# Three row buffers for the streamed sums of a graph layer, and the edge products and messages of a half chunk taken in pairs between its sub-chunks

## The edit

- `SR` has three buffers in place of two, and three semaphores. The load of a sub-chunk waits until the one three before it is summed. The buffers behind `SR` move; so that they fit, masks and some small tiles get other places (`mask_a`, `cont_b2`, `ca_2`, `e_a2`, `fx_2`, `got_a`, `U`), and DVE copies two masks of 98 columns once.
- In chunks 39 to 51 each engine goes through a *slot*. PE: first sub-chunk, message groups 0 and 1, second sub-chunk, groups 2 and 3, third sub-chunk. ACT: node pieces, first sub-chunk, messages 0 and 1, second, messages 2 and 3, third. DVE: the node scans, two sub-chunks, then names and places (`name_places`), then the third. SP: node rows, a row load, the features, two row loads.
- Part 1 runs in turns of six sub-chunks and four single ones, not in turns of two.

```diff
+ROWS_IN = 3
-        SR = cut(0, 2, JE1, D + 1)
-        at_so = 2 * JE1 * (D + 1)
+        SR = cut(0, ROWS_IN, JE1, D + 1)
+        at_so = ROWS_IN * JE1 * (D + 1)
...
+        def row_buffer(n0):
+            return (n0 - SUBS_A * part_of(n0)) % ROWS_IN
+        def rows_landed(i, per, n0):
+            part = part_of(n0)
+            r = row_buffer(n0)
+            before = len(range(r, SUBS_A, ROWS_IN)) * part
+            return i * (16 * per // ROWS_IN) + 16 * (before + (n0 - SUBS_A * part) // ROWS_IN + 1)
...
-                        b = n0 % 2
-                        sp.wait_ge(scanned, i * (4 * per) + (4 * n0 + 4))
+                        b = row_buffer(n0)
+                        sp.wait_ge(scanned, i * (4 * per) + (4 * (n0 + 4 - ROWS_IN)))
                         sp.dma_start(SR[:, b, 1:JE1].rearrange("p j f -> p (j f)"),
...
+                    def load_slot(i, c0, h, per, n0, subs):
+                        load_nodes(i, c0, h)
+                        if subs:
+                            load_sub(i, per, n0)
+                        load_features(i, c0, h)
+                        for k in range(1, subs):
+                            load_sub(i, per, n0 + k)
...
@@ ScalarE
-                for k in range(NH):
+            def messages(i, c0, h, ks, first=False):
+                if 0 in ks and not first:
                     act.wait_ge(scat[h], i * (16 * JE) + 16 * JE * c0)
+                for k in ks:
...
+            def slot(i, c0, h, per, n0, subs):
+                turn_nodes(i, c0, h)
+                for k in range(subs):
+                    store_sub(i, per, n0 + k, n0 + k + 1 != SUBS_A)
+                    if k < 2:
+                        messages(i, c0, h, (2 * k, 2 * k + 1))
...
@@ TensorE
+                    def slot(i, c0, h, per, n0, subs):
+                        for k in range(subs):
+                            turn_sub(i, per, n0 + k)
+                            if k < 2:
+                                edge_groups(i, c0, h, (2 * k, 2 * k + 1))
...
@@ VectorE
-            dve.sem_inc(scanned, 8)
+            dve.sem_inc(scanned, 12)
...
+            def slot(i, c0, h, per, n0, subs):
+                expand_nodes(i, c0, h)
+                for k in range(subs):
+                    sum_sub(i, per, n0 + k, n0 + k + 1 != SUBS_A)
+                    if k == 1:
+                        name_places(i, c0, h)
...
+                done(dve.tensor_copy(mask_a, ends_f[:, 1, :]))
+                done(dve.tensor_copy(mask[:, :], ends_f[:, 3, :]))
```

More of the change, by code:

```diff
@@ L239, in build @@
         got = {l: cut(0, NT, row_out(l)) for l in LAYERS}
[L240 removed]
+        got_a = cut(15328, NT, D)
         h_s = cut(7056, GT, D)
@@ L453, in build @@
         xs_scan = sem("xs_scan")
-        sr_in = [sem(f"sr_in{b}") for b in range(2)]
+        sr_in = [sem(f"sr_in{b}") for b in range(ROWS_IN)]
         prev_ok = sem("prev_ok")
@@ L1123, in store_sub @@
                               SO[:, b]).then_inc(so_out[b], 16)
-            edge_half(0, 0, 0, True)
-            edge_half(0, 0, 1, True)
+            def slot(i, c0, h, per, n0, subs):
[4 more added lines that the diff above has]
+                        messages(i, c0, h, (2 * k, 2 * k + 1))
+            for h in range(2):
+                turn_nodes(0, 0, h)
+                messages(0, 0, h, range(NH), True)
             with act.Fori(1, CA + 1) as i:
                 for h in range(2):
-                    edge_half(i, 0, h)
+                    turn_nodes(i, 0, h)
+                    messages(i, 0, h, range(NH))
             repeat_flags(0, 0, 0)
@@ L1132, in _ @@
                 for h in range(2):
-                    edge_half(i, CA + 1, h)
-                    for k in range(PER_CHUNK // 2):
-                        store_sub(i, PER_CHUNK, PER_CHUNK // 2 * h + k)
+                    slot(i, CA + 1, h, PER_CHUNK, PER_CHUNK // 2 * h, PER_CHUNK // 2)
             for h in range(2):
[L1137 to L1140, removed]
+                slot(0, CH - 1, h, 0, FULL * PER_CHUNK + 2 * h, 2)
             repeat_flags(0, 0, SUBS_A)
[L1142 to L1146, removed]
+            with act.Fori(0, SUBS_B // PER_CHUNK) as i:
+                for k in range(PER_CHUNK):
+                    store_sub(i, PER_CHUNK, SUBS_A + k)
+            for k in range(SUBS_B // PER_CHUNK * PER_CHUNK, SUBS_B):
+                store_sub(0, 0, SUBS_A + k, k + 1 < SUBS_B)
             def copy_u(g):
@@ L1323, in _, with edge_groups @@
                 if l == GINE:
[L1324 to L1327, removed]
+                    def edge_groups(i, c0, h, ks):
+                        if 0 in ks:
+                            pe.wait_ge(xs_scan, i * 8 + (8 * c0 + 4 * h + 8))
+                            pe.wait_ge(ea_in[h], i * 16 + (16 * c0 + 16))
+                        for k in ks:
                             j0, j1 = SUMS * k, min(SUMS * (k + 1), JE)
@@ L1752, in end_part @@
                          op0=ALU.mult, op1=ALU.add))
-                dve.wait_ge(scanned, 4 * last + 8)
+                dve.wait_ge(scanned, 4 * last + 12)
                 settle()
@@ L1783, in gine_edges @@
                 dve.sem_inc(loop_ok, 1)
-                edge_half(0, 0, 0, True)
-                edge_half(0, 0, 1, True)
+                for h in range(2):
+                    expand_nodes(0, 0, h)
+                    name_places(0, 0, h, True)
                 with s.loop(CA, 2, 1) as i:
                     for h in range(2):
-                        edge_half(i, 0, h)
+                        expand_nodes(i, 0, h)
+                        name_places(i, 0, h)
                 begin_part(0)
@@ L1791, in gine_edges @@
                     for h in range(2):
-                        edge_half(i, CA + 1, h)
-                        for k in range(PER_CHUNK // 2):
-                            sum_sub(i, PER_CHUNK, PER_CHUNK // 2 * h + k)
+                        slot(i, CA + 1, h, PER_CHUNK, PER_CHUNK // 2 * h, PER_CHUNK // 2)
                 for h in range(2):
[L1796 to L1799, removed]
+                    slot(0, CH - 1, h, 0, FULL * PER_CHUNK + 2 * h, 2)
                 end_part(0)
                 begin_part(1)
[L1802 to L1806, removed]
+                with s.loop(SUBS_B // PER_CHUNK, SUB_DONE * PER_CHUNK) as i:
+                    for k in range(PER_CHUNK):
+                        sum_sub(i, PER_CHUNK, SUBS_A + k)
+                for k in range(SUBS_B // PER_CHUNK * PER_CHUNK, SUBS_B):
+                    sum_sub(0, 0, SUBS_A + k, k + 1 < SUBS_B)
                 end_part(1)
```

104 lines of the change are left out of this document (55 added, 49 removed).

## The program it belongs to

```python
# h: normalized node features; edge_index = stack([src, dst])
message = relu(h[edge_index[1]] + edge_attr_64)              # 412500 x 64
message_reduce = segment_sum(message, edge_index[0], 12500)  # summed by src
u = (1.0 + eps) * h + message_reduce
u = u @ W1 + b1
u = relu(layernorm(u) * ln_g + ln_b)
x = x + (u @ W2 + b2)
```

## Where the time went without the edit

| | us |
|---|---|
| median of three executions | 22360.2 |
| profiled execution | 22356.81, its span 22354.9 |
| chunks 0 to 37, scatter alone | 17463.7 to 20463.3 |
| 76 sub-chunks beside the scatter of chunks 38 to 51 | 20463.3 to 21836.7 |
| 28 sub-chunks of part 1 | 21838.6 to 22077.2 |
| ends of part 1, then the end | 22077.2 to 22354.9 |

### One profiled run, no edit

One profiled execution on the slowest core, in us unless ns is written; L12 is line 12 of the kernel. 1 busy time (PEld: TensorE's weight loads), 2 busy tenths in 40 slices (PEclk: granted clock), 3 DMA queues, 4 the chain that ended last, 5 costly groups with the idle time before them and its releaser, 6 DMA issues.

```text
span 22354.9 us, 183416 instructions
## 1 busy us (share of the span) xinstructions
PE 6185.8 (28%) x31504; PEld 4156.0 (19%) x31504; DVE 10637.6 (48%) x10292; ACT 4934.9 (22%) x4756; POOL 16332.7 (73%) x17120
## 2 busy tenths in 40 slices
PE   2000000020000001222222256666664233334665
PEld 1000000010000001122222245555553011111112
DVE  2444444424444443556656658888886111112446
ACT  1222222222222222111111122222221111112332
POOL 6777777677777776777777767777777777777554
PEclk9999999999999999666666655555555666666776
DMA  6322222232222222222222222222221222222443
GB/s 198 84 78 78 83 77 78 74 103 79 82 77 78 82 77 56 57 61 61 65 61 61 64 87 64 60 64 60 60 64 50 84 77 77 77 78 103 181 178 131
DMA packets 881683, 1847.82 MB, mean 83 GB/s; under 512 B 432005, under 2 KB 466725, under 8 KB 853193
## 3 DMA queue, kind: packets, MB, share of 16 engines
q0 software_dynamic: 547328, 572.64, 12.2%
q10 hardware_dynamic: 96224, 721.35, 8.2%
q1 hardware_dynamic: 237545, 548.88, 7.5%
HBM read 1010.83 MB, written 929.36 MB: 87 GB/s over the span
## 4 chain that ended last, share of the span: by engine, by line
POOL 67%; issue 23%; PE 3%; DMA 3%; DVE 2%; ACT 1%; ACTq 0%; SPq 0%; POOLq 0%; DVEq 0%
POOL region L748 55%; POOL by_src L840 10%; DMA region<-by_src 2%; PE ps L1341 1%; DVE region L1721 1%; POOL q_rel L812 1%; PE ps L1331 1%; PE ps L1288 1%; PE ps L1333 0%; POOL h_edge L824 0%; PE ps L1290 0%; POOL q_one L812 0%; ACTq L904 0%; DVE region L1690 0%; ACT region L1116 0%
## 5 line engine op out<-in xcount | busy, mean ns | idle before, releaser
L748 POOL DMA_INDIRECT region<-table,idx x12688 | 11973.6, 944 | 3936.9 <-issue 3876.5
L840 POOL DMA_INDIRECT by_src<-region,idx x3224 | 3125.1, 969 | 1263.3 <-issue 991.8
L1376 PE MATMUL ps<-ident,region 128*68 128x128 f32 (+1 forms) x3 | 1.3, 444 | 7982.8 <-DVE region L2246 7982.8
L2170 DVE TENSOR_TENSOR region<-ps,region 128x248 f32<-128x248 f32 (+1 forms) x156 | 74.5, 478 | 3899.6 <-DMA region<-table,idx 3899.6
L1968 DVE TENSOR_TENSOR region<-ps,region 128x2048 bf16<-128x2048 f32 x833 | 1845.7, 2216 | 17.1 <-DVE region L1962 7.9
L1232 PE MATMUL ps<-region 98*128 98x128 f32 x6448 | 1658.5, 438 | 319.3 <-DVEq L2045 192.6
L975 ACT COPY region<-region 128x4216 f32<-128x4216 f32 (+1 forms) x156 | 1182.3, 7579 | 2478.1 <-DVE region L2216 2478.1
L1331 PE MATMUL ps<-region,ident 128*128 128x512 f32 (+1 forms) x832 | 798.4, 1053 | 2808.4 <-ACT region L1096 1535.8
L1232 PEld LDWEIGHTS ps<-region 98*128 98x128 f32 x6448 | 1456.3, 330 | 406.6 <-DVEq L2045 269.4
L1376 PEld LDWEIGHTS ps<-ident,region 128*68 128x68 f32 (+1 forms) x3 | 0.5, 152 | 7983.5 <-DVE region L2246 7983.5
L2126 DVE TENSOR_TENSOR_SCAN region<-region,ps 128x1008 f32<-128x1008 f32 x624 | 1382.9, 2244 | 10.7
(11 more groups left out here) (313 smaller groups left out, 16405.5 us busy)
## 6 DMA issues: line engine op xcount, KB each, us to landing
sums<-region ACTq DMA_DIRECT2D x104, 2232.0 KB
row_list<-table SPq DMA_DIRECT2D x13312, 0.3 KB
region<-table,idx POOLq DMA_INDIRECT x12688
row_list<-table SPq DMA_DIRECT2D x6656, 0.3 KB
row_list<-table SPq DMA_DIRECT2D x6656, 0.2 KB
sums<-region ACTq DMA_DIRECT2D x52, 2046.0 KB
region<-by_src SPq DMA_DIRECT2D x104, 1007.5 KB, 5.3
h_edge<-zeros_d SPq DMA_DIRECT2D x208, 496.0 KB
```

Source lines behind the costliest of these rows:

```text
L748: pool.indirect_dma_start(out=to, out_offset=None, in_=table, in_offset=bass.IndirectOffsetOnAxis(ap=index, axis=0)).then_inc(s, 16)
L840: pool.indirect_dma_start(out=by_src, out_offset=bass.IndirectOffsetOnAxis(ap=idx[:, h, j:j + 1], axis=0), in_=MSG[:, h, j, :], in_offset= ...
```

## Forecast, written ahead of the run

A chain of waits, 52.1 us a half chunk, bounds part 0; POOL would need 39.5. Gains 266.2 + 27.5 - 0.4 = 293 us take 22356.8 to 22063.5, plus 3.4 gives 22067; 8-in-10 range 22045 to 22130.

## Timing with the edit

Run time went down by 1.3%.

The changed kernel took 22061.0 us (median of four executions, 22059.9 to 22061.1), against 22358.9 for the kernel before in the same comparison: ratio 0.9867, 95% interval 0.985 to 0.9884. The prediction was 22067. The profiled execution took 22061.1, its span is 22059.2, which is 295.7 less than before.

The account below looks back on a forecast made before the run.

Parts of the forecast that it names:

- POOL takes over in part 0 and 868 scatters run back to back: Part 0, 28 half chunks: scatters at 1.273 us each, last starting 1103.9 us after the first; gain 266.2 us.
- The path of a slot, 36.7 us: Longest path through a slot when nothing waits for POOL: 36.7 us, 2.8 below POOL's 39.5.
- 7.3 us are to spare: Slot counted from the wait for the scatters until that wait is reached again: 32.2 us against POOL's 39.5.
- The third buffer hides the slot's loads: Row loads in the slots: issued at least 14 us before DVE asks, so their waits cost nothing.
- Cover lost means 15 us a slot again: Slots: if the row loads are no longer hidden, their landing costs 15 us a slot again.
- Part 1: 28 sub-chunks at PE's turning of 7.17 us, 200.6 us against 229.1, less 1 us for three loads at once; gain 27.5 us.
- Nothing for busier neighbours: Part 0: a scatter keeps its price of 968 to 969 ns although DVE and the DMAs are busier; cost nothing.
- The 28 us: Part 0: at most 28 us over 28 half chunks if DVE's short copies and marks block POOL's descriptor writing.
- A: Rival, part 0: the slot, not POOL, stays the bound; near 22110 at 43 us, near 22180 at 46 us; chance 0.13.
- B: Rival: part 1 stays at 8.2 us a sub-chunk because loads, stores and fetches collide; 22095 us; chance 0.09.
- C: Rival, slots: slower, as messages hang behind row loads on PE and SP; 54.5 us a slot, near 22388; chance 0.04.
- D: Rival: some wait keeps the engines as serial as before, only part 1 or nothing gains; 22335 to 22360; chance 0.04.

Follow-up runs that it names:

- e10: The changed kernel unedited, measured again as a reference: 22078.6 us, ratio 0.9870 to the kernel before.
- e3: The changed kernel with eight more copies of 128 x 496 on ACT at the start of each slot: 22102.1 us, ratio 0.9887 to the kernel before.
- e4: The changed kernel with twenty more copies of 128 x 496 on ACT at the start of each slot: 22288.3 us, ratio 0.9970 to the kernel before.
- e2: The changed kernel with two row buffers instead of three, new order kept: 22117.7 us, ratio 0.9883 to the kernel before.
- e1: The changed kernel with the old order within a slot, three row buffers kept: 22171.7 us, ratio 0.9907 to the kernel before.
- e8: The changed kernel with the old slot order, except that PE's first turning stands ahead of its four message groups: 22062.0 us, ratio 0.9869 to the kernel before.
- e5: The changed kernel with six more 128 x 690 fp32 SBUF copies on DVE in each slot: 22096.4 us, ratio 0.9874 to the kernel before.

## Looking back

### Why the prediction was right

The mechanism was right: POOL becomes the bound of part 0, and PE's turning that of part 1. That 22067 lies within 6 us of 22061.0 is partly luck. The gain in part 0 was put 2.8 us too high and that in part 1 2.8 us too low, and another measurement of the changed kernel (e10) gave 22078.6.

- *POOL takes over in part 0 and 868 scatters run back to back.* Right: 1106.8 us from first to last start against 1103.9. The one scatter of 3.26 us makes 2.3 of the difference. Predicted gain 266.2, measured 263.4.
- *The path of a slot, 36.7 us.* Right in its parts and their order, 37.4 by e3 and e4. It is close under 39.5; 2.1 us more in it would have begun to cost, so the forecast had less room than its two figures say.
- *"7.3 us are to spare" at the wait for the scatters.* Wrong, though the forecast didn't hang on it. The loop through the engines takes 37.4 us whether or not one of them waits for POOL; counting from the wait left out the second turning, which then is done before the wait ends, but still has its place in the next turn of the loop. ACT's wait for the scatters is long (181.5 us in 26) and is not room.
- *The third buffer hides the slot's loads.* The loads are hidden, as said, but the buffer isn't what does it: e2 has them hidden with two. The prediction put the credit on the wrong edit. Its cost at nothing was right. "Cover lost means 15 us a slot again" was not: in the new order cover from the third buffer isn't needed (e2), and in the old one it was worth 7.8 us a slot (e1).
- *The pairs.* The prediction priced the whole order and did not say which move mattered. With three buffers it is the first turning beside the node step (e8).
- *Part 1.* Predicted 200.6 us and 1 us for three loads at once, measured 198.8 and no such cost (4.67 us to the first landing). Gain 30.3 against 27.5.
- *Nothing for busier neighbours.* Right. The mean of 972 against 969 ns comes from the one long scatter, which the kernel before has too, outside the stretch of the earlier trace rows; without it the 868 scatters have a mean of 969 ns in both traces. The 28 us that the prediction worked out as the most that a slot's short copies could cost did not come. e5 shows that the effect exists, and when.
- Rivals: A missed by 2 us a slot; e3 shows what it would have looked like. B, C and D did not happen.

### What to carry to other kernels

Find the longest loop through the engines and compare it with the next engine's own time per turn; the gain stops there, and what is left between the two is the room, however long an engine seems to wait. In a loop in which several engines work in program order, look for the work that is ready first and stands behind something that isn't: with the third buffer in place, moving that one piece was worth as much as the whole new order. Taking 15.3 us of waits out of a loop gave 7.8, because what had run beside them took their place. A second or third buffer is worth what the loads still expose after that, which here was one stretch only.

### What the runs showed of the hardware

All of this is at a granted clock of 1.00. A turning by matmul with the stride on the side read from SBUF takes 0.89 us a record of 496 columns; with the stride on the side written to PSUM and reads in runs of 16 it takes 0.56 (four in 2.25 us). In the message groups reads in order take 0.43 for 512 (0.86 for two records), strided ones 0.86. How the 0.56 divides between the write's stride and the short runs of the read was not measured.

An indirect scatter from POOL that starts while DVE is in a copy from SBUF to SBUF, or in an instruction with two SBUF inputs, ends 0.84 us behind that instruction's end (18 copies with 0.21 us or more to go in e5, one long instruction in each of twelve traces). A reduction of 2.6 us held up none.
